# One operand of the edge sort through PSUM, by a copy on ScalarE

## The diff under test

In each `pair` and `up` stage ScalarE first copies the upper elements of all pairs, 128x1024, to PSUM banks 6 and 7 (`half`). VectorE's minimum and maximum then take the lower elements from SBUF as before and the upper ones from PSUM. The copy for stage u stands in ScalarE's order behind the step in which stage u-1 runs (`half_when`) and waits for that stage to end (or, behind a `turn`, for its last eviction); VectorE waits for the copy (`s_half`). The bodies of ScalarE's loop over the steps that hold the sort are written out, as those of VectorE already are. There are 171 such stages: 55 `pair` and 116 `up`.

```diff
--- before.py
+++ after.py
@@ -108,6 +108,7 @@
 
         ps = ctx.enter_context(nc.psum_tensor("ps", [P, 8, 512], F32))
         flat = ps[:, :, :].rearrange("p b c -> p (b c)")
+        half = flat[:, 6 * 512:8 * 512]
         agg = sb("agg", [P, NBT * P])
         tab_a = sb("tab_a", [P, TAB])
         blocks = sb("blocks", [1, NTP], I32)
@@ -398,6 +399,7 @@
         s_key = sem("s_key")
         s_sort = sem("s_sort")
         s_stp = sem("s_stp")
+        s_half = sem("s_half")
         s_sev = sem("s_sev")
         s_keys = sem("s_keys")
         s_kpad = sem("s_kpad")
@@ -489,6 +491,16 @@
             return sum(1 for row in STAGES[:u] if row[0] != "turn")
 
         PLAIN = plain_before(len(STAGES))
+        HALVES = [u for u, row in enumerate(STAGES) if row[0] in ("pair", "up")]
+
+        def half_when(u):
+
+            if u == 0:
+                return WHEN[0] - 1
+            return WHEN[u - 1] + (8 if u - 1 in TURNS else 0)
+
+        HALF_AT = {half_when(u): n for n, u in enumerate(HALVES)}
+        assert len(HALF_AT) == len(HALVES)
         WIN_BODY = 14
 
         class Lt:
@@ -1290,6 +1302,21 @@
                     after(act, s_st[at.s], 16 * at.before)
                     a_(h2e[at.s], ps[:, 4 + at.s, :], ACT.Copy).then_inc(s_h2e, 1)
 
+            def copy_half(at):
+
+                if at not in HALF_AT:
+                    return
+                u = HALVES[HALF_AT[at]]
+                _, _, j = STAGES[u]
+                if u == 0:
+                    act.wait_ge(s_key, 5)
+                elif u - 1 in TURNS:
+                    act.wait_ge(s_sev, 4 * (TURNS.index(u - 1) + 1))
+                else:
+                    act.wait_ge(s_sort, plain_before(u))
+                upper = sort_b[u % 2].rearrange("p (m t s) -> p m t s", t=2, s=1 << j)[:, :, 1, :]
+                a_(half.rearrange("p (m s) -> p m s", s=1 << j), upper, ACT.Copy).then_inc(s_half, 1)
+
             for q in (s_h1, s_h2e):
                 act.sem_inc(q, 2)
             act.sem_inc(s_bf, 1)
@@ -1311,7 +1338,12 @@
                     copy_tables(l, s, s)
                 for k in range(LG):
                     step(l, 0, k, lo=True, following=1)
-                with loop(act, 1, NL - 1) as i:
+                sorting = SORT_END + 1 if l == 1 else 1
+                for i in range(1, sorting):
+                    for k in range(LG):
+                        step(l, i, k, following=i + 1)
+                        copy_half(i * LG + k)
+                with loop(act, sorting, NL - 1) as i:
                     for k in range(LG):
                         step(l, i, k, following=i + 1)
                 again = 0 if l < 2 else None
@@ -1655,27 +1687,26 @@
 
                 kind, phase, j = STAGES[u]
                 of, to = sort_b[u % 2], sort_b[(u + 1) % 2]
-                if u == 0:
-                    dve.wait_ge(s_key, 5)
-                elif STAGES[u - 1][0] == "turn":
-                    dve.wait_ge(s_sev, 4 * (TURNS.index(u - 1) + 1))
-                else:
+                if kind == "sign":
                     dve.wait_ge(s_sort, plain_before(u))
-                if kind == "sign":
                     last = v.tensor_scalar(to, of, sign_c, None, ALU.mult)
                 elif kind == "pair":
+                    dve.wait_ge(s_half, HALVES.index(u) + 1)
                     split = lambda ap: ap.rearrange("p (m d q t s) -> p m d q t s", d=2, t=2, s=1 << j,
                                                     q=1 << (phase - 1 - j))
                     a_, b_ = split(of), split(to)
+                    c_ = half.rearrange("p (m d q s) -> p m d q s", d=2, s=1 << j, q=1 << (phase - 1 - j))
                     for d in range(2):
-                        one, two_ = a_[:, :, d, :, 0, :], a_[:, :, d, :, 1, :]
+                        one, two_ = a_[:, :, d, :, 0, :], c_[:, :, d, :, :]
                         v.tensor_tensor(b_[:, :, d, :, d, :], one, two_, ALU.min)
                         last = v.tensor_tensor(b_[:, :, d, :, 1 - d, :], one, two_, ALU.max)
                 else:
+                    dve.wait_ge(s_half, HALVES.index(u) + 1)
                     split = lambda ap: ap.rearrange("p (m t s) -> p m t s", t=2, s=1 << j)
                     a_, b_ = split(of), split(to)
-                    v.tensor_tensor(b_[:, :, 0, :], a_[:, :, 0, :], a_[:, :, 1, :], ALU.min)
-                    last = v.tensor_tensor(b_[:, :, 1, :], a_[:, :, 0, :], a_[:, :, 1, :], ALU.max)
+                    c_ = half.rearrange("p (m s) -> p m s", s=1 << j)
+                    v.tensor_tensor(b_[:, :, 0, :], a_[:, :, 0, :], c_, ALU.min)
+                    last = v.tensor_tensor(b_[:, :, 1, :], a_[:, :, 0, :], c_, ALU.max)
                 last.then_inc(s_sort, 1)
 
             def evict_keys(u, r):
```

## The computation

```python
def _edge_conv(x, src, dst, W1, b1, W2, b2, n_nodes):     # three times: in, hid, out
    xi = x[dst]
    xj = x[src]
    m = jnp.concatenate([xi, xj - xi], axis=-1)
    h = jax.nn.relu(m @ W1 + b1) @ W2 + b2
    agg = jax.ops.segment_max(h, dst, num_segments=n_nodes)
    return jnp.where(jnp.isfinite(agg), agg, 0.0)
...
    x = _layernorm(x + <the three edge convolutions>(x), axis=-1)
...
    row = src + n * rel                                   # relational layer
    deg = jax.ops.segment_sum(ones, row, num_segments=r * n)
    inv = 1.0 / deg
    msg = node_emb[dst] * inv[row][:, None]
    agg = jax.ops.segment_sum(msg, row, num_segments=r * n)
    out = jnp.einsum('rij,rnj->ni', weights, agg.reshape(r, n, e))
    return jax.nn.relu(out)
```

## Where the time went without the edit

| what | value |
| --- | --- |
| time, median of 3 runs | 9493.6 us (9481.14 to 9501.83) |
| the profiled execution's own time | 9484.55 us |
| its span | 9482.7 us |
| GpSimd busy | 6937.6 us (73%) |
| TensorE busy | 6683.6 us (70%) |
| VectorE busy | 5276.5 us (56%) |
| ScalarE busy | 4896.8 us (52%) |
| L966, first product of a tile, on TensorE | 1610.1 us idle before it, of which 1540.6 for the gathered rows (DMA agg<-tab_b,agg) |
| L834, gathers of rows, on GpSimd | 5136 of them, 4985.8 us busy, 971 ns each; 1595.1 us idle before them, of which issue 1513.4 |

### Profiler output for the unedited kernel

How to read it: one execution, slowest core, us unless ns; L and a number is a source line. 1 busy time by engine, 2 the same in 40 slices (tenths; PEclk the granted TensorE clock), 3 DMA queues, 4 the chain that set the end, 5 groups by cost and what they waited for, 6 DMA issues and landing times. The chain is left out here.

```text
span 9482.7 us, 160130 instructions
## 1 busy us (share of the span) xinstructions
PE 6683.6 (70%) x41098; PEld 5232.2 (55%) x41098; DVE 5276.5 (56%) x9611; ACT 4896.8 (52%) x11866; POOL 6937.6 (73%) x7196
## 2 busy tenths in 40 slices
PE   6777777876677777777667777778768555555555
PEld 5666666665555666666555666666654333333333
DVE  5666666665577666666546555555556333333334
ACT  2444444443344444444434444444446777777776
POOL 4777777776777777777777777777764777777775
PEclk9999999998899999999989999999999777777777
DMA  5665556664455555565545665566656222222222
GB/s 145 158 157 158 158 158 156 158 160 126 129 151 149 152 153 150 151 147 148 151 126 147 167 161 162 163 157 158 158 151 250 54 54 54 54 54 54 54 54 67
DMA packets 896156, 1259.78 MB, mean 133 GB/s; under 512 B 185847, under 2 KB 601079, under 8 KB 895270
## 3 DMA queue, kind: packets, MB, share of 16 engines
q1 hardware_dynamic: 650494, 784.23, 26.7%
q0 software_dynamic: 230048, 471.99, 22.7%
q10 hardware_dynamic: 15408, 0.88, 0.1%
HBM read 834.14 MB, written 424.01 MB: 133 GB/s over the span
## 5 line engine op out<-in xcount | busy, mean ns | idle before, releaser
L834 POOL DMA_INDIRECT agg<-tab_b,agg x5136 | 4985.8, 971 | 1595.1 <-issue 1513.4
L968 PE MATMUL ps<-tab_a 128*128 128x128 f32 x20544 | 3064.2, 283 | 6.3 <-issue 6.3
L968 PEld LDWEIGHTS ps<-tab_a 128*128 128x128 f32 x20544 | 2859.9, 201 | 9.1 <-issue 9.1
L966 PE MATMUL ps<-ident,agg 128*128 128x128 f32 x5136 | 1476.5, 287 | 1610.1 <-DMA agg<-tab_b,agg 1540.6
L1593 DVE TENSOR_TENSOR_SCAN agg<-agg,ps 128x512 f32<-128x512 bf16 x1284 | 1639.7, 1277 | 1689.4 <-PE ps L975 1687.4
L1279 ACT ACTIVATE agg<-ps 128x512 f32<-128x512 f32 x1284 | 767.2, 598 | 3481.0 <-PE ps L968 3462.1
L891 POOL DMA_INDIRECT work<-z_tab,work x1708 | 1611.9, 944 | 576.1 <-issue 499.8
L1163 PE MATMUL ps<-tab_a,work 128*128 128x256 f32 x3416 | 1226.2, 522 | 916.1 <-DMA work<-z_tab,work 656.5
L966 PEld LDWEIGHTS ps<-ident,agg 128*128 128x128 f32 x5136 | 751.0, 146 | 1844.9 <-issue 1428.8
L1270 ACT ACTIVATE tab_a<-tab_a 128x256 f32 x5136 | 1713.7, 404 | 52.2 <-issue 40.7
L1163 PEld LDWEIGHTS ps<-tab_a,work 128*128 128x128 f32 x3416 | 840.1, 257 | 1302.7 <-DVE tab_a L2038 1110.5
(11 more groups left out here) (252 smaller groups left out, 2975.4 us busy)
## 6 DMA issues: line engine op xcount, KB each, us to landing
agg<-row_two SPq DMA_DIRECT2D x1284, 256.0 KB
scan_rows<-agg SPq DMA_DIRECT2D x1284, 256.0 KB
agg<-tab_b,agg POOLq DMA_INDIRECT x5136
z_tab<-tab_a SPq DMA_DIRECT2D x84, 512.0 KB, 3.6
work<-z_tab,work POOLq DMA_INDIRECT x1708, 2.5
tab_b<-work SPq DMA_DIRECT2D x42, 448.0 KB, 3.0
work<-in_x SPq DMA_DIRECT2D x26, 448.0 KB, 5.4
z_tab<-work SPq DMA_DIRECT2D x14, 512.0 KB, 3.8
```

The lines of the kernel that those rows point to most:

```text
L834: g.indirect_dma_start(rows[k][:, t, :], None, tab_b, bass.IndirectOffsetOnAxis(ap=idx[at.h][:, at.j * GT + t:at.j * GT + t + 1], axis=0)) ...
L966: mm(to, rows[at.k][:, t, :], ident[:, :], is_transpose=True, start=True, stop=False)
L968: last = mm(to, tabs[at.s][:, t, h * P:(h + 1) * P], hot_t[at.s][:, h, t * P:(t + 1) * P], start=False, stop=(h == 1))
```

## Measured

The edit saved 1.2% of the run time.

The changed kernel takes 9377.24 us (median of 6 runs, 9375.29 to 9380.24) against 9493.15 us (6 runs, 9481.14 to 9501.83): a ratio of 0.9879, with a 95% interval of 0.9866 to 0.9891. It is 116 us faster. The profiled executions, to which all rows belong, took 9484.55 us before and 9378.27 us after, 106.3 us apart.

A forecast was written before the change was run, and what follows sets the result against it. The prediction took GpSimd's gathers to bound the sorting layer. From 9493.15 us it took off 83 us for shorter gathers, with 0 us for the copies and no gain in minimum and maximum: 9410 us, range 9380 to 9460.

The forecast's parts named there:

- the direction: Whole kernel: the change makes it faster, chance 0.88, against 0.05 for within 0.2% and 0.07 for slower.
- the mechanism: Sorting layer: minimum and maximum with two SBUF operands block the gather; with one operand in PSUM they won't.
- GpSimd bounds the sorting layer: Sorting layer: time is the number of gathers times (0.30 us issue plus one's length); only the length can change.
- Minimum and maximum gain nothing themselves: VectorE in the sort: 512 elements take 665 ns from PSUM and SBUF, 678 ns from SBUF alone; no gain.
- The copies cost nothing: ScalarE: 171 added copies, 1.1 us each, 190 us in all, fit into its idle time: 0 us.
- The feared way to a slower kernel: ScalarE: waiting copies hold back relu and table copies; 190 us lost against 83 saved, 9600 us; slower had chance 0.07.
- the term for the removed holds: Sorting layer's gathers: shorter without the blocking, saving 83 us, taken between estimates of 77 and 99 us.
- 99 us from mean lengths: Sorting layer: 1522 gathers shorten from a mean of 1.010 us to the third layer's 0.945 us, saving 99 us.
- 77 us from the pace of the third layer: Sorting layer: 1522 gathers at the third layer's 1800 us per 1425 take 1923 us against 2000, saving 77 us.
- a few two-SBUF operations remain: Sorting layer: the reason given for taking 83 us as the saving, when mean lengths gave 99 us.

## Review

### Why the direction and the mechanism were right and the size too small

**The main cause.** Before the change, the minimum and the maximum of the sort read both inputs from SBUF. A gather that GpSimd started while one of them ran was held until that operation ended. Such holds made 107.0 us, over 149 of the 1712 gathers of the sorting layer; with one input copied to PSUM there are none, and the layer is 107.0 us shorter (2247.8 to 2140.8 us). With the copies, the waits and the written-out loop kept and only the copy's target moved back to SBUF, most of the holds returned, and the time rose to 9476.73 us. The sum over the layer's gathers of what each took beyond 0.944 us, the excess, was 111.2 us before, 4.2 us after, and 93.6 us with that target moved back. The Trainium skill states the clash, in SBUF — State Buffer, section Who interferes with whom: "A DVE instruction with two SBUF inputs contends with a GpSimd instruction that reads SBUF". The runs agree in both directions: the excess was 68.8 and 69.4 us with only the minimum or only the maximum reading two SBUF inputs, and 4.2 us with neither.

**GpSimd bounds the sorting layer: right.** Between two of the layer's gathers it was idle for its issue time alone, 0.30 to 0.32 us, before the change and after. Less the excess the layer takes 2136.5 to 2136.7 us in the traces of all eight executions, those with parts of the change among them.

**Minimum and maximum gain nothing themselves: right.** 512 elements took 676 ns with one input in PSUM and 678 ns without.

**The copies cost nothing: right as far as the runs can tell.** They were taken at 1.1 us each and as fitting into ScalarE's idle time; they measured 1.04 us, 178 us in all. The feared way to a slower kernel, copies that hold back the relu behind them, did not occur: with every copy made twice the ratio to the kernel before stayed at 0.9879 (0.9863 to 0.9896), and the sorting layer was 2.4 us longer. VectorE waited 64 us for copies over the layer, and that cost nothing either, since the layer less its excess did not change.

**The size: wrong, by the term for the removed holds.** The prediction took 83 us for it, which gave 9410 us with a low bound of 9380. The gathers gave back 106.9 us, and the time was 9377 us. With 106.9 us in place of 83 the same sum gives 9387 us; of the 10 us that are left, 8.6 us are what the traced execution of before lies under the median of before. Longer holds in the median run would explain them; that run was not traced. The prediction had two estimates, 99 us from mean lengths and 77 us from the pace of the third layer, and leaned to the second. Three things were wrong in that:

- The 1800 us of the third layer that set the pace held 15 other gathers (L842, L850) of that layer's own, busy 14.4 us and idle 4.6 us before them. Without these 19.0 us the pace is 1781 / 1425 = 1.250 us per gather, which is 0.945 us of length and 0.305 us of issue, and the 77 us become 2000 - 1522 x 1.250 = 98 us. The two estimates did not disagree.
- The stretch that was read began at 2600 us. The first minimum of the sort ran at 2531 us, and the layer has 1712 gathers, not 1522; over all of them the holds by minimum and maximum come to 107.0 us.
- That "a few two-SBUF operations remain" was a guess at a loss and had no row behind it. Such operations and a few others outside the minimum and maximum held gathers before as well (4.6 us over the layer, against 4.7 after), most of it ahead of 2600 us. In the stretch that was read the changed kernel has 1512.6 us over 1602 gathers, 0.3 us above 0.944 each.

The medians are 116 us apart and the profiled executions 106. How much is held varies from one execution to the next: two traces of the kernel before have an excess of 111.2 and 119.2 us, in executions 11.4 us apart. The times of before spread over 20.7 us and those of after over 5.0 us.

**What stays open.** With the copies to SBUF the kernel was still 26 us faster than before the change (ratio 0.9973), though both operations read two SBUF inputs. The traces give 17.6 us less of excess, with 7 gathers over 2.1 us where there were 16; the two traced executions are only 4.0 us apart, since 9.6 us came back outside the gathers (4508.4 against 4498.8 us), and no run says why. The written-out loop is ruled out: put alone into the kernel before it gave a ratio of 0.9997. What is left is the wait for the copy and the copy itself, which would shift the minimum against the starts of the gathers: within stages of 1024 elements 26 gathers and not 40 started within 0.1 us of a minimum's start, and 5 and not 11 were held through the minimum and the maximum both. That is how the trace reads; the wait was not tried by itself.

### What to carry to other kernels

Where GpSimd's indirect DMAs set the pace, compare the mean length of one between stretches with and without other work. Here 1009 against 946 ns, over 1712 gathers, was 107 us of a kernel in which GpSimd looked simply busy. If VectorE operations with two SBUF inputs run in the long stretch, bring one input through PSUM, even at the price of a copy on an engine with idle time; and since each such operation holds by itself, mend all of them, as mending the maximum alone gave about 42 of the 107 us in the traces (excess 111.2 to 68.8; 50 us by the medians), and the minimum alone as much (111.2 to 69.4). To size it, sum the excess over every instruction of the stage, and clear the pace that it is compared with of what only that other stage holds. Look at other VectorE operations too: a memset and one-input operations held gathers here as well.

### What the runs showed of the hardware that was not expected

- For the minimum and the maximum what counts is where a gather starts, not how long it overlaps. Before the change, 130 gathers started up to 0.9 us ahead of a stage's first operation and ran on into it, and 126 of them took no more than 1 us; the other four had started less than 0.05 us ahead and took 3.20 to 3.34 us. Of the 93 that started between 0.02 us after the start of a minimum of 1024 elements and 0.1 us before its end, 82 ended 0.80 to 0.82 us after the minimum, and 10 as long after the maximum behind it. The Trainium skill, in SBUF — State Buffer, section Who interferes with whom, says that the operands' clash is with GpSimd's reads and not with its writes. A gather does read SBUF, since its rows name `agg`, where its indices lie; which of its accesses is held no trace here shows.
- The price of one gather goes from 0 to 2.1 us by a difference of less than 0.1 us. One that started 0.06 us after a minimum took 1.96 us in some cases, when it got in between the minimum and the maximum, and 3.09 us in others, when it was held through both. In the trace of before 16 gathers took over 2.1 us; with only the minimum or only the maximum reading two SBUF inputs it was one, and that one was held by a memset.
- VectorE paid nothing. The 105 minima of 1024 elements that held a gather took 1202 ns on average, the 11 others 1200 ns, and after the change the mean was 1208 ns. The group before the change:

```profile
L1677 DVE TENSOR_TENSOR work<-work 128x1024 f32<-128x1024 f32 x116 | 139.4, 1202 | 0.0
```

- Two SBUF inputs are not the only thing that holds a gather. In the changed kernel a gather that started inside a memset of 128x2048, which has no input, took 3.61 us; one inside a multiplication of a 128x2048 tensor by one value for each partition (L1692) took 1.77 us; and in the third layer one inside a scan of two SBUF inputs (L1792) took 4.82 us. Copies of 128x2048 from SBUF to SBUF (L1801, L1803) held gathers that were already running: two that had started 0.13 and 0.49 us ahead of such a copy ended 0.12 us after it, having taken 1.45 and 1.81 us. The 1712 gathers of that third layer still have an excess of 24.6 us (busy 1640.7 us), which the change did not touch:

```profile
4977.06 4.46 DVE L1792 TENSOR_TENSOR_SCAN work<-work,ones 128x2048 f32<-128x2048 f32 x1
4977.45 4.82 POOL L846 DMA_INDIRECT agg<-tab_b,agg  x1 [0.30 <-issue]
```
